# Recurrent layer in two halves of tokens, output projection of the first half beside the second, residual added by accumulating DMA

## The chip, the cores and the metric

The kernel runs on all 8 cores of one Trainium2 chip, each core with its own 2048 tokens of a sequence (and 128 warm-up tokens ahead of them), with no traffic between the cores. The metric is device time in microseconds of the slowest core. Below, PE is the matmul engine (TensorE), DVE is VectorE, ACT is ScalarE, POOL is GpSimd and SP is SyncE, which only issues DMAs here.

## What is computed

Two layers of a model with D = 1024. In each, `x = x + s * silu(ffn(layernorm(x)))`, where s comes from a mixing branch. The change touches only the second layer, and of the first only where its result x1 is stored:

```python
# layer 1, xn = layernorm(x1)
i_raw, f_raw, g_raw = xn @ Wi, xn @ Wf, xn @ Wg
i_raw, f_raw = causal_conv4(i_raw), causal_conv4(f_raw)
f = sigmoid(f_raw); i = silu(i_raw) * (1 - f)
h[t] = f[t] * h[t-1] + i[t]                    # over tokens
o = h * rsqrt(mean(h*h) + eps) * gnw * silu(g_raw)
s = o @ Wo
# mixture of experts, top 2 of 8
gates = top2(softmax(xn @ Wg_e)) / sum
m = sum over the 2 experts of gate * (xn @ We[e] + be[e])
y = x1 + s * silu(m)
```

## The kernel before, in words

Every engine has its program written by hand (`sp_program`, `act_program`, `dve_program`, `pool_program`, `pe_program`); the order of the work is the order of the code, and the engines meet at semaphores.

Layer 0 ends with tiles of 128 tokens of x1: `x1_add` (L1247) adds x to them in SBUF by an accumulating DMA that POOL issues, and `x1_store` (L415) writes them to `x1_scr` in HBM. The normalized tokens go to `xn1_d` (rows, for the experts) and, transposed, to the SBUF tile `xn1T`.

Layer 1's recurrent part is cut into NG = 40 steps, one for a block m of 128 channels (8 of them) and a group g of tokens. Group 0 is the warm-up of 128 tokens (a short step, without gate and output), groups 1 to 4 have 512 tokens (full steps). Step k has m = k // 5 and g = k % 5: all tokens of one channel block, then the next block. For each step:

- PE, `l1_mm` (L1550): 8 matmuls for i, 8 for f, 8 for g (none in a short step), three steps ahead of the scan. The weights come by `wim_load` (L445) into four buffers `wim`, three loads of 256 KB for each m.
- ACT: `raw_in` (L750), `tap_i`, `tap_f` (L769, L778), `i_silu` (L786), `f_tanh` (L793), `g_silu` (L803), `h_square` (L811).
- DVE: three taps of `conv` for i and for f (L1054), `gate_scan` (L1065, L1068, the scan L1076, the copy of the last state L1079) and `gated` (L1088), which writes the gated output into a small ring, `slg`.
- SP, `o_store` (L463): the 128 KB of a full step go to `o_d` in HBM. `g_silu` waits until the store of three outputs ago has landed, since it reuses that buffer.
- PE, `rms_mm` (L1564): sums the squares of each token into one PSUM bank, over all channels.

From step 10 on PE also runs the experts' 39 blocks of 128 sorted tokens (`expert`, L1592 and L1596), one in a short step and three in a full one, so in steps 10 to 24. Block b's tokens come by `xs_load` (L473, a transposing DMA); the result goes through `y_evac` (L818) and `y_store` (L823) to `ys_d`. Ahead of them stand the routing, the scatter of the tokens (`xs_d`, L1322) and the load of the experts' weights (`wec`, 16 MB, L1281).

After the last block: POOL's `gather` (L1345) fetches the two experts' rows of each of 16 token tiles (2 x 512 KB a tile, into `mo` and into one of four buffers `gb`), `g_scale` (L829, ACT) and `combine` (L1174, DVE) join them, `m_silu` (L833) follows. A gather of tile T waits for combine(T - 4). At step S1 = 26 SP loads `wo1_sb` (2 MB) and then the parts of `oT`, the outputs of all channels, back from `o_d` (L524, 512 KB for each m; five at once, the others as they come).

After step 39 and the last `oT` part, PE runs the output projection (L1637): for each of 16 tiles two groups of 8 matmuls, in three pairs of PSUM banks. DVE multiplies each group with the token's factor and `mo` (L1202), POOL adds x1 (L1355) from `x1r`, which SP loads from `x1_scr` (L550), and SP stores the tile of y (L553, L556).

## Time and profile before

| what | us |
| --- | --- |
| time, median of 3 runs | 1764.05 (1763.43 to 1822.95) |
| the profiled execution | 1755.85 |
| its span on the slowest core (core 4), on which all rows below are read | 1754.3 |
| spans of the other cores | 1718.9 to 1750.3 |
| share of the span: PE, DVE, ACT, POOL busy | 69%, 70%, 48%, 27% |

The shares are averages over stages of different kinds; what bounds a stage is read from a window of it, or from the chain of waits that ended last.

### The profile page before, as it was taken

The page shows a single profiled execution, that of the slowest core. Times are in us where ns is not written, and L with a number is a line of the kernel's source. Part 1 is how long each engine was busy: PE and PEld are TensorE (multiplying, and loading weights), DVE is VectorE, ACT ScalarE, POOL GpSimd, SP SyncE. Part 2 cuts the span into 40 slices and gives each one's busy share as a digit, 9 for nine tenths or more (in the row PEclk, how much of TensorE's full clock was granted, in tenths as well). Part 3 has the DMA queues.
Part 4 walks back from the last instruction along what each step waited for, and adds up shares of the span by engine and source line. Part 5 has one row for each costly group of instructions (what it writes and reads, how often), then busy time and mean ns, then how long its engine had stood idle before and what let it go on. Part 6 is the DMA issues. An engine that isn't in the chain of part 4 may idle for free.

```text
span 1754.3 us, 22852 instructions; the slowest of 8 cores (1718.9 to 1754.3 us)
## 1 busy us (share of the span) xinstructions
PE 1211.8 (69%) x5827; PEld 553.8 (32%) x5827; DVE 1223.5 (70%) x1640; ACT 833.4 (48%) x1743; POOL 471.6 (27%) x358
## 2 busy tenths in 40 slices
PE   1046557656453587999999999756489999946458
PEld 1022223222221233444444444323133344412223
DVE  6678999897774585988888887468533334448953
ACT  2167767776753222554554545435233344437720
POOL 3122222222221122334334343417200000023326
PEclk9977788777676888999999999987678899978769
DMA  9757777789985497598988978999945464575547
GB/s 191 168 141 170 165 192 178 175 182 206 196 189 125 91 165 123 115 189 177 201 185 188 201 165 177 202 302 343 221 101 138 102 163 129 141 241 180 168 132 270
DMA packets 341042, 310.88 MB, mean 177 GB/s; under 512 B 270236, under 2 KB 278828, under 8 KB 339572
## 3 DMA queue, kind: packets, MB, share of 16 engines
q1 hardware_dynamic: 311716, 201.91, 48.7%
q0 software_dynamic: 17968, 87.07, 22.9%
q10 hardware_dynamic: 11232, 20.45, 3.5%
q8 instruction: 52, 0.85, 0.2%
q14 instruction: 74, 0.61, 0.1%
HBM read 197.25 MB, written 108.27 MB: 174 GB/s over the span
## 4 chain that ended last, share of the span: by engine, by line
PE 35%; DVE 20%; DMA 14%; issue 13%; ACT 7%; SPq 6%; POOL 3%; DVEq 1%; ACTq 0%; POOLq 0%
PE pp L1596 8%; PE pp L1384 5%; PE pp L1453 5%; PE pp L1455 4%; DVE uam L941 4%; PE pp L1550 4%; DVE ubuf L956 4%; PE pp L1474 3%; PE pp L1637 3%; SPq L493 3%; ACT qn_bf L639 3%; POOL xs_d L1322 2%; DMA ubuf<-wg_nat 2%; DVE uam L947 2%; DVE usc L944 2%
## 5 line engine op out<-in xcount | busy, mean ns | idle before, releaser
L1231 POOL TENSOR_TENSOR ubig<-ubig,usc 128x1024 bf16<-128x1024 bf16 (+1 forms) x136 | 251.2, 1850 | 688.6 <-DVE ubig L959 688.6
L1453 PE MATMUL pp<-wgT,xqT 128*128 128x512 bf16 (+1 forms) x816 | 292.3, 366 | 52.5 <-DVE ubuf L936 28.1
L1455 PE MATMUL pp<-wuT,xqT 128*128 128x512 bf16 (+1 forms) x816 | 291.2, 366 | 0.0
L1550 PE MATMUL pp<-xn1T,wim 128*128 128x512 bf16 (+1 forms) x896 | 212.1, 399 | 114.4 <-ACT slg L803 98.4
L566 ACT ACTIVATE ubig<-ubuf 128x1024 bf16<-128x1024 f32 (+1 forms) x136 | 142.8, 1050 | 250.7 <-DVE ubuf L949 207.5
L1381 PE MATMUL pp<-bias,sel 65*128 65x512 bf16 x102 | 46.3, 454 | 259.2 <-ACT qn_bf L639 149.0
L941 DVE TENSOR_REDUCE uam<-ubuf 128x64 f32<-128x1024 f32 (+1 forms) x136 | 157.7, 1160 | 73.1 <-ACT ubuf L689 22.5
L1474 PE MATMUL pp<-wdT,hqT 128*128 128x512 bf16 x748 | 174.5, 387 | 20.3 <-DMA wdT<-wdq_d 11.7
L949 DVE TENSOR_TENSOR ubuf<-ubuf,uam 128x1024 f32<-128x1024 f32 (+1 forms) x136 | 164.8, 1212 | 14.9 <-DVE uam L947 0.9
L959 DVE SCALAR_TENSOR_TENSOR ubig<-ubig,ubuf 128x1024 bf16<-128x1024 bf16 (+1 forms) x136 | 162.6, 1196 | 14.5 <-DVE ubuf L956 0.5
L1054 DVE SCALAR_TENSOR_TENSOR ci<-rawi,conv_i_sb,ci 128x512 f32<-128x512 f32 (+1 forms) x120 | 80.4, 670 | 115.5 <-ACT ci L769 106.4
L1596 PE MATMUL pp<-wec,xsT 128*128 x624 | 160.5, 404 | 0.0
L1550 PEld LDWEIGHTS pp<-xn1T,wim 128*128 128x128 bf16 x896 | 88.5, 107 | 228.0 <-issue 173.3
L956 DVE SCALAR_TENSOR_TENSOR ubuf<-ubig,ubuf 128x1024 f32<-128x1024 bf16 (+1 forms) x136 | 160.0, 1176 | 0.0
L696 ACT ACTIVATE ubuf<-pp 128x512 f32<-128x512 f32 x102 | 56.9, 562 | 155.7 <-PE pp L1455 141.8
L1453 PEld LDWEIGHTS pp<-wgT,xqT 128*128 128x128 bf16 x816 | 80.7, 99 | 144.0 <-issue 64.2
L818 ACT ACTIVATE ysh<-pp 128x512 f32<-128x512 f32 x78 | 46.6, 598 | 147.6 <-PE pp L1596 118.9
L1345 POOL DMA_INDIRECT mo<-ys_d,idx x16 | 17.9, 1120 | 367.0 <-DMA ys_d<-ysh 287.8
L1474 PEld LDWEIGHTS pp<-wdT,hqT 128*128 128x128 bf16 x748 | 73.3, 99 | 108.2 <-issue 29.5
L1455 PEld LDWEIGHTS pp<-wuT,xqT 128*128 128x128 bf16 x816 | 80.6, 99 | 83.9 <-issue 4.1
L936 DVE TENSOR_TENSOR ubuf<-ubuf,pp 128x512 f32<-128x512 f32 x102 | 62.8, 638 | 61.4 <-ACT ubuf L696 61.2
L1384 PE MATMUL pp<-wq_sb,xnT 128*128 128x512 bf16 x272 | 100.8, 537 | 0.0
(213 smaller groups left out, 1876.8 us busy)
## 6 DMA issues: line engine op xcount, KB each, us to landing
ys_d<-ysh ACTq DMA_DIRECT2D x78, 256.0 KB, 3.3
xbuf<-xin SPq DMA_DIRECT2D x34, 512.0 KB, 5.7
weE_d<-WeE POOLq DMA_DIRECT2D x32, 512.0 KB, 8.4
wec<-weE_d POOLq DMA_DIRECT2D x8, 2048.0 KB
ubuf<-wg_nat SPq DMA_DIRECT2D x22, 512.0 KB, 4.4
ubuf<-wu_nat SPq DMA_DIRECT2D x22, 512.0 KB, 4.0
xs_d<-wgT SPq DMA_DIRECT2D x13, 768.0 KB, 5.3
s_scr<-s_t SPq DMA_DIRECT2D x17, 512.0 KB, 5.8
```

Source lines behind the costliest of these rows:

```text
L566: e.activation(out=ubig[i % R][:, 0:width(i)], in_=ubuf[i % R][:, 0:width(i)], func=AF.Abs, scale=BIGK).then_inc(sm("u_big"), 1)
L941: inc(e.tensor_reduce(out=uam[r][:, 0:nb], in_=blocks(ubuf[r][:, 0:F], 16), axis=AX.X, op=ALU.max, apply_absolute_value=True))
L949: e.tensor_tensor(out=blocks(ubuf[r][:, 0:F], 16), in0=blocks(ubuf[r][:, 0:F], 16), in1=each16(uam[r], nb), op=ALU.mult).then_inc(sm("u_no ...
L956: inc(e.scalar_tensor_tensor(out=ubuf[r][:, 0:F], in0=ubig[r][:, 0:F], scalar=BIGMIN, in1=ubuf[r][:, 0:F], op0=ALU.max, op1=ALU.subtract))
L959: e.scalar_tensor_tensor(out=ubig[r][:, 0:F], in0=ubig[r][:, 0:F], scalar=BIGMIN, in1=ubuf[r][:, 0:F], op0=ALU.max, op1=ALU.subtract).then ...
L1231: e.tensor_tensor(out=out, in0=out, in1=each16(usc[r], nb), op=ALU.mult).then_inc(sm("u_full"), 1)
L1384: ins = e.matmul(out[:], lhs[:, 128 * k:128 * (k + 1)], w[:, D * k + 512 * n:D * k + 512 * (n + 1)], start=False, stop=(k == KC - 1))
L1453: e.matmul(pp[2 * (s % 3)][:, 0:n], lhs, wgT[:, IFF * k + o:IFF * k + o + n], start=(k == 0), stop=(k == KC - 1))
L1455: ins = e.matmul(pp[2 * (s % 3) + 1][:, 0:n], lhs, wuT[:, IFF * k + o:IFF * k + o + n], start=(k == 0), stop=(k == KC - 1))
L1474: ins = e.matmul(pp[d_bank(t) + n][:], hqT[t % HR][:, 128 * k:128 * (k + 1)], wdT[:, D * k + 512 * n:D * k + 512 * (n + 1)], start=(k == 0 ...
L1550: ins = e.matmul(pp[bank][:, 0:gn], wim[q % 4][:, 128 * c:128 * (c + 1)], xn1T[:, TP * c + go:TP * c + go + gn], start=(c == 0), stop=(c = ...
L1596: ins = e.matmul(pp[6 + n][:], xsT[b % 3][:, 128 * c:128 * (c + 1)], wec[c][:, bass.ds(at_n, 512)], start=False, stop=(c == KC - 1))
```

## The change

1. The steps are ordered in two halves: STEPS has (m, g) for g = 0, 1, 2 of all eight m (24 steps, 8 of them short), then g = 3, 4 of all m (16 full steps). The scan's state at the end of group 2 is kept for each m (`hc`), and so are the last three columns of the raw projections (`halo`). The weights of each m are loaded twice, in 16 sets of three.
2. The experts' blocks start at step 13 rather than 10 and so end at step SE = 27. Eight outputs rather than seven find a buffer ahead of the experts (three `slg`, five halves of `xsT`).
3. From step KD = 28 on `gated` writes into `oT` directly; `o_store` is left out. `gated(28)` waits for the experts' last block, since `oT` lies over their weights. `g_silu` then waits for `gated`, no longer for a store.
4. `wo1_sb` is loaded at step 29, and the stored part of `oT` at step 30 by two DMAs (2 MB and 0.5 MB), both issued by ACT.
5. The sums of squares are read in two halves. PE runs the output projection `wo(T)` of tiles 0 to 7 in steps 32 to 39, one tile a step, all in one pair of banks (6, 7), and that of tiles 8 to 15 after step 39. DVE's `y_mul(T)` of tiles 0 to 6 stands in steps 33 to 39.
6. `gb` has eight buffers, four of them over the first half of `xn1T`, which is split in two tiles for it. `combine` of tiles 0 to 8 stands in steps 31 to 39.
7. x1 is stored to y itself. At the end POOL adds each finished tile to y in HBM by an accumulating DMA; `x1_scr`, `x1r`, POOL's adds and SP's stores of y are left out. After the DMA of tile T follows the gather of tile T + 8.

```diff
@@ sp_program, x1_store @@
-            e.dma_start(out=x1_scr[128 * t:128 * (t + 1), :], in_=s_tile(t)[:]).then_inc(sm("x1_st%d" % (t % 2)), 16)
+            if t >= 1:
+                e.dma_start(out=yout[128 * (t - 1):128 * t, :], in_=s_tile(t)[:]).then_inc(sm("x1_st%d" % (t % 2)), 16)
@@ build_program @@
+    STEPS = [(m, g) for part in ((0, 1, 2), (3, 4)) for m in range(KC) for g in part]
+    FULL = [g > 0 for m, g in STEPS]
...
-    S0 = 10
+    S0 = 13
...
-    S1 = max(k for k in BLK if BLK[k]) + 2
-    SG = S1 + 1
+    SE = max(k for k in BLK if BLK[k])
+    KD = SE + 1
+    JD = o_count(KD - 1)
+    S1 = SE + 2
+    SG = SE + 3
+    WO0 = SG + 2
+    TH = NTM // 2
...
     def scales_at(s):
-        return [T for T in range(NTM) if SG + 3 * T // 4 == s]
+        return [s - SG] if 0 <= s - SG < NTM else []
...
+    def y_bank(T):
+        return YB[2] if T < TH else YB[(T - TH) % 3]
@@ sp_program @@
-            if s == S1:
-                e.wait_ge(sm("e_mm"), 2 * NBLK)
-                e.wait_ge(sm("wo_c"), 16 * 4)
-                e.dma_start(out=wo1_sb[:], in_=wo1_d[:]).then_inc(sm("wo1_ld"), 16)
-                for c in range((S1 - 1) // 5):
-                    oT_load(c)
@@ act_program @@
-            if j >= 7:
+            if j >= JD + 3:
+                e.wait_ge(sm("o_full"), j - 2)
+            elif j >= NX:
                 e.wait_ge(sm("o_st%d" % (j % 3)), 16 * (j // 3))
...
+        def oT_load(c0, c1, o):
+            src = o_d.rearrange("(c p) t -> p c t", p=128)[:, c0:c1, o:o + T_MAIN // 2]
+            dst = blocks(oT[:, :], T_MAIN)[:, c0:c1, o:o + T_MAIN // 2]
+            e.dma_start(out=dst, in_=src).then_inc(sm("oT_ld"), 16)
...
+            if s == S1:
+                e.wait_ge(sm("e_mm"), 2 * NBLK)
+                e.wait_ge(sm("wo_c"), 16 * 4)
+                e.dma_start(out=wo1_sb[:], in_=wo1_d[:]).then_inc(sm("wo1_ld"), 16)
+            if s == S1 + 1:
+                o_stored(e, 2 * KC)
+                oT_load(0, KC, 0)
+                o_stored(e, JD)
+                oT_load(0, (KD - NHALF) // 2, T_MAIN // 2)
+            if s == SG:
+                rms_sqrt(0)
@@ dve_program @@
+            if k == KD:
+                e.wait_ge(sm("e_mm"), 2 * NBLK)
...
-            e.scalar_tensor_tensor(out=o_buf(j), in0=ci[k % 2][:], scalar=ngnw[:, m:m + 1], in1=o_buf(j),
+            e.scalar_tensor_tensor(out=o_dst(k), in0=ci[k % 2][:], scalar=ngnw[:, m:m + 1], in1=o_buf(j),
...
+        def y_mul(T):
+            e.wait_ge(sm("rms_ms"), 2 if T < TH else 4)
+            e.wait_ge(sm("mo_silu"), T + 1)
+            for n in range(2):
+                dst = mo[:, D * T + 512 * n:D * T + 512 * (n + 1)]
+                e.wait_ge(sm("s1_mm"), 2 * T + n + 1)
+                e.scalar_tensor_tensor(out=dst, in0=pp[y_bank(T) + n][:], scalar=rmsv[:, T:T + 1], in1=dst,
+                                       op0=ALU.mult, op1=ALU.mult).then_inc(sm("y_mul"), 1)
...
             for T in scales_at(s - 1):
                 combine(T)
...
+            for T in scales_at(s - 3):
+                y_mul(T)
@@ pool_program @@
-        for T in range(NTM):
+        for T in range(TH):
             gather(T)
         for T in range(NTM):
-            at_ = mo[:, D * T:D * (T + 1)]
             e.wait_ge(sm("y_mul"), 2 * (T + 1))
-            e.wait_ge(sm("xd_ld%d" % (T % 4)), 16 * (T // 4 + 1))
-            e.tensor_tensor(out=at_, in0=at_, in1=x1r[T % 4][:], op=ALU.add).then_inc(sm("y_full"), 1)
+            e.dma_start(out=yout[128 * T:128 * (T + 1), :], in_=mo[:, D * T:D * (T + 1)],
+                        accum_op=ALU.add).then_inc(sm("y_st"), 16)
+            if T + TH < NTM:
+                gather(T + TH)
@@ pe_program @@
+        def wo(T):
+            if T == 0:
+                e.wait_ge(sm("oT_ld"), 32)
+                e.wait_ge(sm("wo1_ld"), 16)
+                e.wait_ge(sm("ev"), 2 * NBLK)
+            if T == TH:
+                e.wait_ge(sm("o_full"), 4 * KC)
+                e.wait_ge(sm("i_raw"), NG)
+                e.wait_ge(sm("f_raw"), NG)
+            for n in range(2):
+                if T < TH:
+                    wt(e, "y_mul", 2 * (T - 1) + n + 1)
+                elif T >= TH + 2:
+                    e.wait_ge(sm("y_mul"), 2 * (T - 3) + n + 1)
...
+            if s == NG - 1:
+                rms_mm(NG - 1)
+            if 0 <= s - WO0 < TH:
+                wo(s - WO0)
+        for T in range(NG - WO0, NTM):
+            wo(T)
```

On PE, from the last experts' steps to the end, the order before is this (L1550 is `l1_mm`, L1564 `rms_mm`, L1637 the output projection; `wo_sb` stands for the tile wo1_sb):

```order
L1564 MATMUL pp<-onesb,sqb 128x1 x4
L1550 MATMUL pp<-xn1T,wim 128x512 x24
L1564 MATMUL pp<-onesb,sqb 128x1 x4
L1550 MATMUL pp<-xn1T,wim 128x512 x32
L1564 MATMUL pp<-onesb,sqb 128x1 x16
L1637 MATMUL pp<-wo_sb,oT 128x512 x256
```

And in the changed kernel, the last rows of PE (L1619 is `l1_mm`, L1636 `rms_mm`, L1690 the output projection):

```order
L1690 MATMUL pp<-wo_sb,oT 128x512 x16
L1619 MATMUL pp<-xn1Tb,wim 128x512 x16
L1636 MATMUL pp<-onesb,sqb 128x1 x4
L1619 MATMUL pp<-xn1Tb,wim 128x512 x8
L1690 MATMUL pp<-wo_sb,oT 128x512 x16
L1636 MATMUL pp<-onesb,sqb 128x1 x4
L1690 MATMUL pp<-wo_sb,oT 128x512 x16
L1636 MATMUL pp<-onesb,sqb 128x1 x4
L1690 MATMUL pp<-wo_sb,oT 128x512 x16
L1636 MATMUL pp<-onesb,sqb 128x1 x8
L1690 MATMUL pp<-wo_sb,oT 128x512 x144
```

Of the 256 matmuls of the projection, 112 (seven tiles) stand ahead of the last sum of squares and 144 (nine tiles) behind it.

On DVE, one step near the end before (L1054 conv, L1174 combine):

```order
L1065 SCALAR_TENSOR_TENSOR ci0<-cf0,ci0 128x512
L1068 TENSOR_SCALAR cf0<-cf0 128x512
L1076 SCALAR_TENSOR_TENSOR ci0<-cf0,hc,ci0 128x512
L1079 COPY hc<-ci0 128x1
L1088 SCALAR_TENSOR_TENSOR slg0<-ci0,ngnw,slg0 128x512
L1054 SCALAR_TENSOR_TENSOR cf1<-rawf1,conv_f_sb,cf1 128x512 x3
L1174 SCALAR_TENSOR_TENSOR mo<-gb2,al2,mo 128x1024
```

And now (L1134 is `gated`, L1220 `combine`, L1240 `y_mul`):

```order
L1104 SCALAR_TENSOR_TENSOR ci0<-cf0,ci0 128x512
L1107 TENSOR_SCALAR cf0<-cf0 128x512
L1119 SCALAR_TENSOR_TENSOR ci0<-cf0,hc,ci0 128x512
L1123 COPY hc<-ci0 128x1
L1134 SCALAR_TENSOR_TENSOR oT<-ci0,ngnw,slg1 128x512
L1093 SCALAR_TENSOR_TENSOR cf1<-rawf1,conv_f_sb,cf1 128x512 x3
L1220 SCALAR_TENSOR_TENSOR mo<-gb5,al2,mo 128x1024
L1240 SCALAR_TENSOR_TENSOR mo<-pp6,rmsv,mo 128x512
L1240 SCALAR_TENSOR_TENSOR mo<-pp7,rmsv,mo 128x512
L1093 SCALAR_TENSOR_TENSOR ci0<-rawi0,conv_i_sb,ci0 128x512 x3
```

The gated output goes to `oT`, and two multiplications of the output have joined the step.

## Rows read from the trace of the kernel before

**Rows 1.** Windows: experts, steps after them, output projection.

```profile
core 4: us, PE busy (x) PEld busy (x) DVE busy (x) ACT busy (x) POOL busy (x), PEclk, DMA share, GB/s
1275.00:1537.00 262.00, 240.87 (x1069) 104.76 (x1068) 102.07 (x168) 107.17 (x216) 0.00 (x0) 0.90 0.50 128
1537.00:1689.00 152.00, 65.06 (x324) 28.70 (x323) 111.93 (x168) 90.58 (x157) 37.11 (x32) 0.73 0.55 178
1689.00:1747.00 58.00, 57.39 (x256) 25.41 (x256) 23.76 (x32) 0.00 (x0) 35.33 (x15) 0.96 0.79 264
```

**Rows 2.** Chain that ended last: start, length, what.

```profile
1233.34 17.64 DMA xs_d<-wec,idx
1251.64 21.47 DMA wec<-weE_d
...
1553.92 22.62 DMA o_d<-slg
...
1681.50 1.92 DMA o_d<-slg
1683.53 4.73 DMA oT<-o_d
1688.97 57.43 PE pp L1637 x256
```

**Rows 3.** Timeline of SP at the experts' end: start, length, what.

```profile
1549.49 0.64 SPq L537 DMA_DIRECT2D wo_sb<-wo_d  x1
1550.33 3.48 SPq L524 DMA_DIRECT2D oT<-o_d  x5
1553.92 38.05 SPq L463 DMA_DIRECT2D o_d<-slg  x4
```

**Rows 4.** Timeline of DVE: the stall, full steps, first and last multiplications of the output.

```profile
1578.45 0.69 DVE L1065 SCALAR_TENSOR_TENSOR ci<-cf,ci 128x512 f32<-128x512 f32 x1 [19.56 <-ACT cf L793]
...
1657.62 2.46 DVE L1054 SCALAR_TENSOR_TENSOR ci<-rawi,conv_i_sb,ci 128x512 f32<-128x512 f32 x3
...
1665.91 2.47 DVE L1174 SCALAR_TENSOR_TENSOR mo<-gb,al,mo 128x1024 f32<-128x1024 f32 x2
1668.31 2.45 DVE L1054 SCALAR_TENSOR_TENSOR ci<-rawi,conv_i_sb,ci 128x512 f32<-128x512 f32 x3
...
1692.65 0.75 DVE L1202 SCALAR_TENSOR_TENSOR mo<-pp,rmsv,mo 128x512 f32<-128x512 f32 x1 [8.00 <-PE pp L1637]
1694.70 0.75 DVE L1202 SCALAR_TENSOR_TENSOR mo<-pp,rmsv,mo 128x512 f32<-128x512 f32 x1 [1.30 <-PE pp L1637]
...
1746.50 0.75 DVE L1202 SCALAR_TENSOR_TENSOR mo<-pp,rmsv,mo 128x512 f32<-128x512 f32 x1 [0.97 <-PE pp L1637]
```

**Rows 5.** DMAs of 1150 to 1275 us: all bytes, then the loads of the projection weights.

```profile
DMA packets 14030, 35.41 MB, mean 283 GB/s; under 512 B 4180, under 2 KB 5204, under 8 KB 14020
...
wim<-wifg_d SPq DMA_DIRECT2D x6, 256.0 KB
```

**Rows 6.** Timeline of PE: first expert, last experts, a short and a full step.

```profile
1274.61 0.59 PE L1592 MATMUL pp<-be_rep,ohm 128*128 128x512 bf16 x1 [16.97 <-issue]
...
1534.76 1.89 PE L1596 MATMUL pp<-wec,xsT 128*128 x8
...
1550.22 0.61 PE L1550 MATMUL pp<-xn1T,wim 128*128 128x128 bf16 x8 [0.83 <-DMA wim<-wifg_d]
...
1600.63 5.34 PE L1550 MATMUL pp<-xn1T,wim 128*128 128x512 bf16 x24
```

**Rows 7.** Waits of PE, 1270 to 1540 us: total, times, longest.

```profile
PE pp L1550 <- ACT slg L803: 18.7, 9, 2.2
```

**Rows 8.** DMAs of 1533 to 1580 us: GB/s in 40 slices.

```profile
GB/s 120 333 0 0 401 45 0 21 216 237 101 272 281 286 303 249 317 321 340 363 322 335 359 300 363 248 345 359 331 352 335 342 338 339 290 168 53 0 0 7
```

**Rows 9.** DMAs of 512 KB: the store of y, and L1247, the accumulate of x1.

```profile
y<-mo SPq DMA_DIRECT2D x16, 512.0 KB, 6.7
...
DMA to landing us min/median/max: 5.7/8.2/12.3
```

More of the change, by code:

```diff
@@ L222, in build_program @@
     free_group("D")
[L223 removed]
+    gb2 = [alloc("F", "gb%d" % i, (128, D)) for i in range(4, 8)]
     gap1 = alloc("F", "gap1", (128, KC * TP - 8 * D), BF16)
@@ L528, in sp_program @@
             nb = blocks_at(s + 1)
-            if s + 3 < NG and (s + 3) % 5 == 4:
-                for q in range(3 * ((s + 3) // 5) + 4, 3 * ((s + 3) // 5) + 7):
+            if 0 <= s + 3 < NG and WLAST[WSET[s + 3]] == s + 3:
+                for q in range(3 * WSET[s + 3] + 4, 3 * WSET[s + 3] + 7):
                     wim_load(q)
@@ L870, in act_program @@
                 m_silu(T)
-        e.wait_ge(sm("rms_ms"), 1)
-        e.activation(out=rmsv[:], in_=rmsv[:], func=AF.Sqrt).then_inc(sm("rms_sd"), 1)
-        for T in range(max(scales_at(NG - 3)) + 1, NTM):
-            m_silu(T)
+            if s == S1:
[9 more added lines that the diff above has]
+                rms_sqrt(0)
+        rms_sqrt(1)
+        for T in range(NG - SG, NTM):
+            g_scale(T)
+            m_silu(T - 2)
+        m_silu(NTM - 2)
+        m_silu(NTM - 1)
     def dve_program(e):
@@ L1601, in expert @@
                 e.free_register(reg)
+        def wo(T):
[12 more added lines that the diff above has]
+                    e.wait_ge(sm("y_mul"), 2 * (T - 3) + n + 1)
+                for c in range(KC):
+                    ins = e.matmul(pp[y_bank(T) + n][:],
+                                   oT[:, T_MAIN * c + 128 * T:T_MAIN * c + 128 * (T + 1)],
+                                   wo1_sb[:, D * c + 512 * n:D * c + 512 * (n + 1)],
+                                   start=(c == 0), stop=(c == KC - 1))
+                ins.then_inc(sm("s1_mm"), 1)
         z_late(NT - 6)
```

241 lines of the change are left out of this document (126 added, 115 removed).

## The prediction

> **What bounds the kernel now.** I read the windows first, since the shares of the whole span mix three stages of layer 1 [rows 1]. From 1275 to 1537 us PE is busy for 240.87 of 262 us with the experts and the projections of the steps. From 1537 to 1689 PE is busy for 65 of 152 us and DVE for 112: the remaining steps are DVE's. From 1689 to 1747 PE is busy for 57.39 of 58 us with the output projection, and DVE for 24. So a stage with an idle PE is followed by one in which PE works alone. The chain of waits [rows 2] shows three pieces there that the change touches: 22.62 us for a store of an output, 1.92 + 4.73 us for the last store and its way back into `oT`, and 57.43 us for 256 matmuls. The timeline of SP [rows 3] shows why the first is long: the store issued at 1553.92 stands on SP's queue behind 2 MB of `wo1_sb` and five loads of `oT`. `g_silu` waits for it, and DVE stands idle for 19.56 us behind ACT until 1578.45 [rows 4]. Ahead of the experts the queues are full (35.41 MB in 125 us [rows 5]), and PE waits 17 us for the first block, to 1274.6 [rows 6].
>
> **Before the experts.** The first 13 steps hold the same 8 full steps as the first 10 did, and three more short ones. A short step has a quarter of the columns and no gated output, so it costs DVE at most half of a full one's 8.29 us (worked out below), 12 us for three. PE waits idle for 17 us there [rows 6], so I cost this work at nothing; without that cover it would be 12 us. Their weights are another matter. In this window six loads of `wim` are issued [rows 5]; in the new order the sets of steps 2, 5, 8, 11 and 14 are loaded in it, 15 loads. Nine loads of 256 KB are 2.36 MB, at 283 GB/s [rows 5] 8.3 us. The chain in that stretch is a DMA that waits its turn (the scatter 17.64 us, then the experts' weights 21.47 us [rows 2]). The transposing loads of the first three blocks are issued behind the eighth output, about 8 us later than now by the two extra short steps ahead of it. I take the 8.3 us in full; the bounds are 0 (a gap elsewhere in the queues takes the loads) and 15 (the late transposes add to it). Experts start at 1274.6 + 8.3 = 1282.9.
>
> **The experts' stage.** It has the same 39 blocks. The steps projected in it are 16 to 30 instead of 13 to 27: one short step fewer (16 matmuls, 1.2 us, as eight take 0.61) and one full one more (24 in 5.3 us [rows 6]), +4.1 us. In nine steps PE waits some 2.1 us for `g_silu` behind the first block's copy [rows 7], which needs a full step after a full one; now there are ten: +2.1. The last experts end at 1536.6 [rows 6]; now 1536.6 + 8.3 + 6.2 = 1551.1.
>
> **The steps after the experts, on DVE.** `gated(28)` waits for the last block, so DVE stands at 28 of 39 when it is released, and 11 full steps remain. Behind the wait are queued that multiplication (0.7) and conv f of step 29 (2.4), for which ACT's tanh waits: 3.1 us. The step: 1657.62 to 1668.31 is one with two combines [rows 4]; less 2 x 1.2 us it is 8.29 us, of which 4.8 are the taps and 3.5 the gate, scan and output.
> Release and first taps: 3.1. Ten steps of 8.29: 82.9. Gate and output of step 39: 3.5. Eight combines ahead of it: 9.6. Six tiles of y in it, 12 multiplications of 0.75 us [rows 4]: 9.0. Together 108.1, so the last output is in `oT` at 1659.2, against 1681.5 now [rows 2].
> The stall of 19.56 us does not stand in this sum. It goes because no store is waited for after step 28, and the loads stand on ACT's queue. What is late next is the data of `wo(0)`. After the release 8 gathers (8 MB), `wo1_sb` (2 MB) and `oT` (2.5 MB) are fetched, 12.5 MB at some 335 GB/s, as in the full slices [rows 8]: 37 us, over 41 us after the release, as the first gather starts 4 us behind it. DVE asks for y of tile 0 some 48 us after the release, and PE needs 3.5 to 7 us for it. So nothing is lost by a few us only; I price it at 0, with 10 us as the other bound, the projections queued behind `wo(0)` on PE being then late for ACT and DVE too.
> PE has 40 matmuls for a step of about 11 us. At full clock these are 8.7 us and hidden; at the lower of its two levels 17.
>
> **The tail.** Behind the last output DVE has one combine (1.2) and y of tile 6 (first half 0.75), and PE waits with tile 7 for that: 1661.2. Then nine tiles, 18 groups. The first comes 3.68 us after PE's start (1688.97 to 1692.65, twice the time of the later ones, so at the lower clock level), the second 2.05, the others (1746.50 - 1694.70) / 30 = 1.73 [rows 2, 4]: 3.7 + 2.1 + 16 x 1.73 = 33.5, and 0.75 for the last multiplication: 1695.4. Before, this stands at 1747.3. The square root and the second `combine` of the tail lie beside PE's first groups, as they fit in 5 us.
> Then the accumulating DMA. Before, adding, storing and ending take 1754.3 - 1747.3 = 7.0 us. The only accumulating DMA in the trace is that of x1 into SBUF: 5.7, 8.2 or 12.3 us to landing [rows 9]; one into HBM is not in it. I take the median and 1 us for the end: 9.2, with 6.7 and 13.3 as bounds. End at 1704.6. POOL's adds (35.33 us for 15, [rows 1]), x1's loads and y's stores lie beside PE now but for the last tile's, so leaving them out gives nothing more.
>
> **The sum.** 1754.3 - 1704.6 = 49.7 us, say 50. By parts: the last output is there 22.3 us earlier (the stall and the shorter rest, less 14.5 of shift); PE starts 2.0 us behind it instead of 7.5, +5.5; seven tiles of projection lie beside the steps, 58.3 - 34.2 = +24.1; the landing is slower, -2.2. The profiled execution was 1755.85, so it would be about 1706; it lies 8 us under the median of the runs shown, and I take the same difference from that: 1764 - 50 = 1714.
> The Trainium skill has a rule that speaks against the last edit. In "Collectives: The Full Stack", under "The bandwidth ceiling: the fold count and why AG ≠ RS ≠ AR", it says that an add in the DMA engines costs no cycles of its own but needs two source reads, and halves the rate where reads are the limit. The trace shows an accumulate of 512 KB at 8.2 us and a store at 6.7 [rows 9], which neither confirms nor excludes a halved rate. By the rule a tile moves 1.05 MB in 3.46 us, 303 GB/s, against 264 measured in the projection's window [rows 1]: 0.5 us more a tile for nine tiles, and the result would be 1718 instead of 1714.
>
> **The rivals.**
> *The transfers are late for tile 0.* If 12.5 MB drain at 264 GB/s, the mean of the projection's window [rows 1], rather than 335, `oT` lands 4 + 47 = 51 us after the release, where PE needs it by 41 to 44; PE, ACT and DVE stand for some 10 us: 1724. For it: eight gathers are in flight at once instead of four, and the first of ACT's loads is issued behind them. Against: the slices [rows 8] hold 335 once gathers and loads overlap.
> *The accumulates don't overlap.* If each holds the queue for its whole 8.2 us, the last eight tiles come at 8.2 us instead of 3.46: +38, 1752, no change that can be told. With 12.3 us each it is 8 x 8.84 = 71 us more: 1785, slower than before. The mechanism is POOL's one queue, and it decides from 3.46 us a tile on; past 9.7 us a tile the kernel is slower than before. For it: `x1_add` is never issued before the last has landed, so the trace shows no overlap. Against: the slices [rows 8] hold 335 GB/s with gathers of that same queue in flight.
> *The projection beside the steps slows them.* At the lower clock 40 matmuls of 0.43 us (twice 5.2 / 24) take 17.3 us in a step of 11. Eight steps of 6.4 more: 51 us, 1765, and the change doesn't do what it says. For it: the granted clock was 0.73 in this stage [rows 1]. Against: PE idles more than half of that stage, and where it had work at 1600.63 24 matmuls took 5.34 us [rows 6].
>
> **How the numbers follow.** A measurement of this kernel tells about 2% from no change, here 1728.8 and 1799.3. The forecast has 0.68, late transfers 0.14, accumulates at their median landing 0.09 and at the longest 0.04, a slow PE 0.05. Faster is the forecast (all but 0.02 of it) and the late transfers but for 0.03: 0.66 + 0.11, and 0.04 for accumulates that overlap in part: 0.81. Slower is the longest landing: 0.04. The rest, 0.15, is no change. The forecast's own range goes from 1714 - 8.3 - 2.5 = 1703 to 1714 + 7 + 10 = 1731; with a few us for what the steps may gain below and half of the accumulates' case above, I give 1699 to 1744.
>
> **What would show it right or wrong.** Right: no wait of ACT for a store of an output after the experts; full steps of about 11 us on DVE from `wo(0)` on, without an idle time over 2 us; 112 matmuls of the projection beside them; from the last scan to the end some 45 us. Wrong: DVE waiting for PE in steps 33 to 36 (late transfers, or a slow PE by the granted clock); y's DMAs landing later and later over the last eight tiles; the first expert block later than 1290; `gated(28)` held long before the last block, which would say that DVE lost more of its lead than I count.

## The result, and the profile after

The median went from 1764.05 us to 1737.9 us (1725.73 to 1751.22). The ratio of after to before is 0.9859, with a 95% interval of 0.9816 to 0.9901. The direction was forecast, the size was not: 1714 would have been a ratio of 0.972. The time lies within the range of 1699 to 1744, but of the gain of 50 us half came (by the ratio, 1.4% of 1764.05 or 25 us). That is less than the 2% from which the prediction counts a difference as one that can be told; it had given such an outcome 0.15. Some executions show a lower granted clock and a longer time on one die: the medians include them, the ratios and the means over executions do not.

The windows of core 1, the slowest of the profiled execution, at the borders of its stages (the same view as [rows 1]: experts, rest of the steps, projection alone, end; the execution took 1725.73 us, its span is 1724.2):

```profile
core 1: us, PE busy (x) PEld busy (x) DVE busy (x) ACT busy (x) POOL busy (x), PEclk, DMA share, GB/s
1295.00:1553.00 258.00, 233.16 (x1075) 103.32 (x1076) 100.92 (x166) 108.65 (x222) 0.00 (x0) 0.95 0.55 140
1553.00:1674.00 121.00, 85.06 (x384) 36.55 (x383) 100.95 (x143) 70.36 (x122) 43.07 (x34) 0.83 0.76 207
1674.00:1705.00 31.00, 30.92 (x144) 13.78 (x141) 20.98 (x27) 16.94 (x17) 13.13 (x13) 1.00 1.02 204
1705.00:1725.00 20.00, 0.00 (x0) 0.00 (x0) 0.75 (x1) 0.00 (x0) 0.85 (x1) 0.63 0.69 105
```

What the change is for happened. 152 us of steps became 121, and 58 us of PE alone became 31. Two things were not forecast: a last stage of 20 us in which only DMA works, and the wait that the chain of waits shows where the stores of [rows 2] stood (these are its longest pieces behind the experts; start, us, what):

```profile
1574.92 32.16 DMA oT<-o_d
1607.43 5.40 PE pp L1690 x16
1667.62 6.02 PE pp L1690 x16
1673.81 31.12 PE pp L1690 x144
```

The timeline of ACT's queue, in place of [rows 3], shows when those loads are issued: `wo1_sb` one step earlier than `oT`.

```profile
1565.62 0.33 ACTq L900 DMA_DIRECT2D wo_sb<-wo_d  x1
1574.35 0.38 ACTq L855 DMA_DIRECT2D oT<-o_d  x1
1574.92 1.07 ACTq L855 DMA_DIRECT2D oT<-o_d  x1
```

DVE's timeline, in place of [rows 4], gives the release by the last block, the first y multiplication, y multiplications in two full steps, and the last one:

```profile
1553.41 0.75 DVE L1134 SCALAR_TENSOR_TENSOR oT<-ci,ngnw,slg 128x512 bf16<-128x512 f32 x1 [1.61 <-PE pp L1668]
...
1611.11 0.75 DVE L1240 SCALAR_TENSOR_TENSOR mo<-pp,rmsv,mo 128x512 f32<-128x512 f32 x1 [9.42 <-PE pp L1690]
...
1655.92 1.40 DVE L1240 SCALAR_TENSOR_TENSOR mo<-pp,rmsv,mo 128x512 f32<-128x512 f32 x2
...
1666.73 1.40 DVE L1240 SCALAR_TENSOR_TENSOR mo<-pp,rmsv,mo 128x512 f32<-128x512 f32 x2
...
1705.03 0.75 DVE L1240 SCALAR_TENSOR_TENSOR mo<-pp,rmsv,mo 128x512 f32<-128x512 f32 x1 [0.97 <-PE pp L1690]
```

The stall of 19.56 us is gone, the full step takes 10.8 us with its combine and y, and DVE waits 9.42 us for `wo(0)`. PE's row behind that is a wait of 14.05 us for `oT`:

```profile
1607.43 5.40 PE L1690 MATMUL pp<-wo_sb,oT 128*128 128x512 bf16 x16 [14.05 <-DMA oT<-o_d]
```

The DMA view of 1555 to 1612 us tells why (GB/s in 40 slices, then issues with KB each and median us to landing):

```profile
GB/s 197 88 116 216 253 338 309 302 276 302 348 310 303 322 286 289 335 308 306 308 319 316 305 346 321 329 318 348 384 315 302 310 341 410 423 342 142 6 0 0
DMA packets 5227, 15.80 MB, mean 277 GB/s; under 512 B 478, under 2 KB 478, under 8 KB 5095
...
wim<-wifg_d SPq DMA_DIRECT2D x9, 256.0 KB
...
oT<-o_d ACTq DMA_DIRECT2D x1, 2048.0 KB, 28.7
oT<-o_d ACTq DMA_DIRECT2D x1, 512.0 KB, 32.2
mo<-ys_d,idx POOLq DMA_INDIRECT x8, 22.8
gb<-ys_d,idx POOLq DMA_INDIRECT x8, 23.8
```

15.8 MB pass, not the 12.5 MB of my count. The count took 512 KB for 0.5 MB, so that its own gathers and loads are 13.1 MB, and it left out the weights for the next steps (nine loads, 2.36 MB). The full slices hold some 310 GB/s. And the tail, 1670 to 1725 us:

```profile
DMA packets 2452, 8.96 MB, mean 163 GB/s; under 512 B 272, under 2 KB 272, under 8 KB 2448
...
q0 software_dynamic: 2448, 8.91, 88.5%
...
y<-mo POOLq DMA_DIRECT2D x10, 512.0 KB, 14.1
mo<-ys_d,idx POOLq DMA_INDIRECT x3, 10.4
gb<-ys_d,idx POOLq DMA_INDIRECT x3, 11.7
```

Here the engines of the DMA are busy for 88.5% and move 163 GB/s: half of what the same engines move ahead of it. An output DMA takes 14.1 us from issue to landing, not 8.2, and the last one ends 18.4 us behind the last multiplication.

Core by core the stages vary, and executions of one kernel differ by up to 43 us on a core (core 1 of the kernel after took 1724.2 us in the profiled execution and 1681.0 in a2_after). So I read the same five stages off the timelines of all eight cores, in two executions of the kernel before (the profiled one and b1_before) and four of the kernel after (with a1_after, a2_after, a3_after). "Last scan" is the start of DVE's last scan. The means, in us:

| stage | before | after | difference | forecast difference |
|---|---|---|---|---|
| layer 1's first matmul to first expert block | 138.3 | 146.5 | +8.2 | +8.3 |
| experts | 250.4 | 253.9 | +3.5 | +6.2 |
| experts' end to last scan | 139.7 | 115.4 | -24.3 | -36.6 |
| last scan to last y multiplication | 67.0 | 36.5 | -30.5 | -29.6 |
| to the end of the span | 7.0 | 13.4 | +6.4 | +2.2 |
| sum | | | -36.7 | -49.5 |

The forecast's differences are those of core 4, whose stage of steps was 142.5 us, 2.8 above the mean. The last scan starts 2.2 us ahead of the end of the last output, of which the prediction speaks. So its durations for the last three stages are 105.9 us (115.4 found), 38.4 (36.5) and 9.2 (13.4).

### The profile page after: what moved, and what is told of

Same layout as the page of the kernel before. It is cut to its first block, busy times and chain, and to the rows that moved or that the text cites. A ratio compares the mean times of both kernels' runs of the same rounds, so it can differ in the third digit from the quotient of the medians.

```text
span 1724.2 us, 22915 instructions; the slowest of 8 cores (1695.8 to 1724.2 us)
## 1 busy us (share of the span) xinstructions
PE 1206.7 (70%) x5828; PEld 551.2 (32%) x5828; DVE 1223.9 (71%) x1642; ACT 840.8 (49%) x1762; POOL 452.4 (26%) x358
## 4 chain that ended last, share of the span: by engine, by line
PE 31%; DVE 25%; issue 15%; DMA 12%; ACT 7%; SPq 4%; another core or an unknown queue 2%; DVEq 1%; POOL 1%; ACTq 1%; POOLq 0%
PE pp L1668 6%; DVE uam L980 5%; PE pp L1522 5%; PE pp L1524 5%; DVE ubuf L995 4%; PE pp L1619 4%; PE pp L1543 3%; PE pp L1453 3%; PE pp L1690 3%; ACT qn_bf L640 2%; DVE uam L986 2%; DVE usc L983 2%; DMA ubuf<-wg_nat 2%; DMA ys_d<-ysh 2%; DMA s_scr<-s_t 2%
## 5 line engine op out<-in xcount | busy, mean ns | idle before, releaser
L980 DVE TENSOR_REDUCE uam<-ubuf 128x64 f32<-128x1024 f32 (+1 forms) x136 | 157.9, 1161 | 79.5 <-DMA ubuf<-wd_nat 24.3
L998 DVE SCALAR_TENSOR_TENSOR ubig<-ubig,ubuf 128x1024 bf16<-128x1024 bf16 (+1 forms) x136 | 163.8, 1204 | 14.5 <-DVE ubuf L995 0.5
L1619 PE MATMUL pp<-xn1Ta,wim 128*128 128x512 bf16 (+1 forms) x512 | 116.6, 386 | 58.9 <-ACT slg L819 23.7
L1668 PE MATMUL pp<-wec,xsT 128*128 x624 | 151.9, 387 | 0.0
L697 ACT ACTIVATE ubuf<-pp 128x512 f32<-128x512 f32 x102 | 56.8, 562 | 145.7 <-PE pp L1524 132.3
L1522 PEld LDWEIGHTS pp<-wgT,xqT 128*128 128x128 bf16 x816 | 80.8, 99 | 142.4 <-issue 63.0
L1619 PE MATMUL pp<-xn1Tb,wim 128*128 128x512 bf16 x384 | 96.6, 408 | 24.9 <-ACT slg L819 21.3
L1413 POOL DMA_INDIRECT mo<-ys_d,idx x16 | 21.9, 1370 | 301.2 <-DMA ys_d<-ysh 297.1
L1450 PEld LDWEIGHTS pp<-bias,sel 65*128 65x128 bf16 x102 | 10.9, 107 | 279.6 <-issue 272.0
```

The source lines that it names most:

```text
L980: inc(e.tensor_reduce(out=uam[r][:, 0:nb], in_=blocks(ubuf[r][:, 0:F], 16), axis=AX.X, op=ALU.max, apply_absolute_value=True))
L998: e.scalar_tensor_tensor(out=ubig[r][:, 0:F], in0=ubig[r][:, 0:F], scalar=BIGMIN, in1=ubuf[r][:, 0:F], op0=ALU.max, op1=ALU.subtract).then ...
L1522: e.matmul(pp[2 * (s % 3)][:, 0:n], lhs, wgT[:, IFF * k + o:IFF * k + o + n], start=(k == 0), stop=(k == KC - 1))
L1619: ins = e.matmul(pp[bank][:, 0:gn], wim[q % 4][:, 128 * c:128 * (c + 1)], xn1_cols(go, gn)[:, c, :], start=(c == 0), stop=(c == KC - 1))
L1668: ins = e.matmul(pp[6 + n][:], xsT[b % 3][:, 128 * c:128 * (c + 1)], wec[c][:, bass.ds(at_n, 512)], start=False, stop=(c == KC - 1))
```

## The experiments

**The controls.** b1_before and a1_after are the two kernels again.

> The kernel before, unchanged, so that its per-core milestones are known in a second execution. If layer 1 starts later in the kernel after because of the change (x1 written to the output tensor instead of a scratch one), the mean start over the cores stays at about 1134 us here, with cores between 1128 and 1139, and the kernel after again shows about 1144. If the ten microseconds are only spread between executions, the mean start moves here too, by 5 us or more, on some cores.

> The kernel after, unchanged. My theory for the missing 24 us: 9 of the end (accumulating DMAs land 18 instead of 9 us behind the last multiply), 9 of the wait for the first projection's operands, the rest from a later start of layer 1. If these belong to the change, the same stall of 8 to 11 us at the first projection and ends of 11 to 18 us show again on all cores, and the ratio is again 0.982 to 0.990. The rival, that layer 1's later start is spread between executions: the starts differ by core from those of the first profile by 5 us or more while the stall and the end stay.

Layer 1 started at 1136.9 us on the mean of the cores in b1_before and at 1134.5 in a1_after, where the first profile of the kernel after had 1144.2. So that later start of ten microseconds was spread between executions, not the tensor x1 is written to. The stall at the first y multiplication was there again on all cores, at 6.6 to 8.5 us a little under the 8 to 11 expected. The ends were 10.5 to 14.5 us (11 to 18 expected), the ratio 0.9873 (0.9765 to 0.9982).

**The accumulate taken away.**

```diff
-            e.dma_start(out=yout[128 * T:128 * (T + 1), :], in_=mo[:, D * T:D * (T + 1)],
-                        accum_op=ALU.add).then_inc(sm("y_st"), 16)
+            e.dma_start(out=yout[128 * T:128 * (T + 1), :], in_=mo[:, D * T:D * (T + 1)]).then_inc(sm("y_st"), 16)
```

> The 16 output DMAs store plainly instead of adding (x1 is left out of the result). If the accumulate is what makes the end long: landings of about 6 us at the median as for plain stores of 512 KB, the end 7 to 9 us instead of 11 to 18 on each core, total 7 to 9 us less than a1_after. If instead the late gathers on the same queue crowd the output DMAs, whatever their kind: the end stays over 11 us and the total within 3 us of a1_after. The spread-of-layer-1 rival says nothing here.

The end fell to 6.9 us on all eight cores, and nothing else moved (steps 115.1, tail 36.4). So the accumulate makes the end long. But gathers ran beside these stores as well; the next question was whether an accumulate alone is slow, or only beside gathers.

**The overlap undone.** All of the projection and its y multiplications behind the steps, all gathers ahead of the output DMAs (the lines on PE and GpSimd; DVE's are moved alike).

```diff
-            if 0 <= s - WO0 < TH:
-                wo(s - WO0)
-        for T in range(NG - WO0, NTM):
+        for T in range(NTM):
             wo(T)
...
-        for T in range(TH):
+        for T in range(NTM):
             gather(T)
```

> The first half's eight projections and y multiplies are no longer done beside the steps of the second half but all behind them; the gathers are issued ahead of all output DMAs. If the overlap is what gains, as forecast: steps from the experts' end to the last scan 105 to 108 us (no stall for oT), and last scan to last multiply 36.4 + 7 x 3.45 to 3.9 = 60 to 64 us, so mean span 10 to 20 us above a1_after's 1701. Rival (the overlap is worth little, because the stall for oT eats it): within 8 us of it. Accumulating DMAs of 16 tiles at 3.5 us each would also show whether their backlog grows: end over 20 us if they can't keep up with 3.5 us a tile, 10 to 15 if they can.

The steps took 97.6 us on the mean and the tail 61.3, the mean span was 1706.2. Of the steps I had expected 105 to 108: that forecast forgot that the y multiplications leave them too. Without the overlap the two stages together take 158.9 us, with it 151.9, and 142.4 in early_hold below, where the stall is gone. So the overlap is worth 16.5 us, and in the kernel after the stall eats 9.5 of them. Its end of 13.4 us instead of 9.2 eats another 4.2, so that the overlap as built leaves 2.8 us. The mean span agrees: it is 5.7 us above a1_after's 1700.6, on another chip on which the kernel before ran 2 us slower. I had expected 10 to 20; the rival, that the stall eats the overlap, said less than 8 and was right. Most of what the kernel after gains it gains without the overlap: from before's 206.7 us to no_overlap are 47.8 us. 16.6 of them are the stall behind the store on the mean of the cores (12.2 to 20.0; core 4's is that of [rows 4]). The rest, that fewer steps are left behind the experts and that the last output is neither stored nor loaded back (6.65 us, [rows 2]), was not taken apart.

The end was 9.2 us here, what I had forecast, with no gather in the tail. The windows of no_overlap's core 0 show at which price:

```profile
1650.00:1690.00 40.00, 40.00 (x187) 18.16 (x186) 24.05 (x30) 9.47 (x9) 10.27 (x12) 1.00 1.02 153
```

And the same view of the kernel before, core 4, where tiles are stored plainly and x1's tiles are loaded at the same pace:

```profile
1700.00:1740.00 40.00, 40.00 (x187) 18.12 (x186) 17.54 (x24) 0.00 (x0) 27.37 (x12) 1.00 0.93 299
```

Accumulates alone keep all 16 engines busy (share 1.02) at 153 GB/s: 0.524 MB in 3.4 us, against PE's 3.46 us a tile. They just keep up, and by this share leave nothing for anyone else. In both windows PE sets the pace; the plain traffic, a store and a load a tile, moves 299 GB/s at a share of 0.93. So a byte of an accumulate takes 2.1 times the engines' time of a plain one (1.02 / 153 against 0.93 / 299). By the rule of the Trainium skill weighed in the prediction ("Collectives: The Full Stack", "The bandwidth ceiling: the fold count and why AG ≠ RS ≠ AR"), an add needs two source reads and halves the rate where reads limit. The trace agrees with the factor of two; that reads are what limits here is not shown. I had spread its cost at 0.5 us a tile from a capacity of 264 GB/s that the gathers of the tail were not counted into.

**Gathers out of the tail.** In ahead_only the gathers from tile 8 on are issued two tiles earlier, behind the combine that frees their buffer.

```diff
-        for T in range(TH):
+        for T in range(TH + 2):
             gather(T)
...
-            if T + TH < NTM:
-                gather(T + TH)
+            if T + TH + 2 < NTM:
+                gather(T + TH + 2)
```

> The kernel after with only the gathers two tiles earlier. By my theory: steps still 114 to 117 with the stall for oT of 8 to 10 us, end 9 to 10 us on every core (against 11 to 18), mean span 3 to 6 us under the kernel after. By the rival: no change of the end.

The ends were 9.0 to 10.6 us on all cores, mean 9.8 against 13.4, and steps and tail stayed at 118.0 and 36.6. So the backlog is accumulates and gathers together: accumulates alone fit, and so do gathers beside plain stores. The mean span (1710.1) was not 3 to 6 us lower, as expected, but higher than a1_after's; this chip's kernel before also ran some 14 us above that one's, so the span can't be read across chips.

**x1 added in SBUF for the last eight tiles.** The other cure: GpSimd adds and SyncE stores plainly.

```diff
+        for T in range(TH, NTM):
+            at_ = mo[:, D * T:D * (T + 1)]
+            e.wait_ge(sm("y_mul"), 2 * (T + 1))
+            e.wait_ge(sm("wim_ld%d" % (T % 4)), 192 + 16 * (T // 4 - 1))
+            e.tensor_tensor(out=at_, in0=at_, in1=gb[T % 8][:], op=ALU.add).then_inc(sm("y_full"), 1)
```

> early_oT and in addition: for the last eight tiles GpSimd adds x1 in SBUF (2.35 us a tile, x1 loaded back from the output tensor into free gather buffers) and SyncE stores plainly; the first eight still accumulate. My theory (backlog of accumulating DMAs at the tail): ends of 7.0 us on every core as in the kernel before, against 11 to 15 in early_oT, steps about 110 us, so 5 us less than early_oT and 9 to 11 less than the kernel after, ratio to before about 0.98. Rival (POOL at 2.35 + its waits becomes the tail's bound, or the x1 loads land late into the gathers): tail from last scan to last multiply stays 36.4, but ends over 10 us.

By its stages it gave nothing over early_oT (below): the last three are 163.6 us together against 159.9. The ends fell to 7.9 to 10.7 us, but the tail rose from 36.4 to 43.3, which neither theory said. Core 0's timeline of ACT names it: the scaling of tiles 14 and 15 waits for their gathers.

```profile
1668.31 1.15 ACT L856 ACTIVATE mo<-mo,al 128x1024 f32<-128x1024 f32 x1 [8.17 <-DMA gb<-ys_d,idx]
1679.38 1.15 ACT L856 ACTIVATE mo<-mo,al 128x1024 f32<-128x1024 f32 x1 [8.98 <-DMA gb<-ys_d,idx]
```

The eight loads of x1 came on top of the same gathers; a gather landed 15.9 us behind its issue at the median there, against 11.7 in the kernel after.

**The loads of `oT`.** First the load of the first half one step earlier, with a semaphore of its own, so that `wo(0)` no longer waits for the second half; then with the gathers of tiles 4 to 7 held behind it as well.

```diff
                 e.dma_start(out=wo1_sb[:], in_=wo1_d[:]).then_inc(sm("wo1_ld"), 16)
-            if s == S1 + 1:
                 o_stored(e, 2 * KC)
                 oT_load(0, KC, 0)
+            if s == S1 + 1:
                 o_stored(e, JD)
-                oT_load(0, (KD - NHALF) // 2, T_MAIN // 2)
+                oT_load(0, (KD - NHALF) // 2, T_MAIN // 2, "oT_ld2")
...
             if T == 0:
-                e.wait_ge(sm("oT_ld"), 32)
+                e.wait_ge(sm("oT_ld"), 16)
...
             if T == TH:
+                e.wait_ge(sm("oT_ld2"), 16)
...
+                e.wait_ge(sm("wo1_ld"), 16)
+                e.wait_ge(sm("oT_ld"), 16)
                 e.wait_ge(sm("i_mm"), NHALF)
```

(The last three lines are in `gather`, for T == 4, and only in early_hold.)

> Only the load of the first half of oT is issued one step earlier, right behind Wo's load, and the second half has a semaphore of its own that the second half's projection waits for. If the first projection waits because its load is issued too late into a busy DMA: the stall on DVE at the first y multiply falls from 9.4 us to 0 to 2 us, and the total by 7 to 9 us. If the DMA's throughput is the limit (Wo, oT, 16 gathers and 9 weight loads together), the load lands only 0 to 3 us earlier than before and the total moves by less than 3 us. A third outcome, the gain given back at the tail because tile 8's gathers come no earlier: stall gone, total within 3 us.

> early_oT, and the gathers of tiles 4 to 7 (4 MB) wait until Wo and the first half of oT have landed. If the loads of oT take 32 to 38 us from issue because the gathers share the DMA with them: they fall to about 22 to 25 us and the first y multiply waits under 1 us, steps (experts' end to last scan) 105 to 107 instead of 110. Rival (the weight loads and Wo are the crowd): landings stay over 30 us and the wait stays 2 to 6 us. Against both: late gathers could make the fourth combine wait, which would show as a wait of GpSimd's gathers on DVE or ACT.

Issued 8.2 us earlier, the first half of `oT` landed after 32 to 38 us instead of 25 to 29. Counted from the experts' end that is no earlier at all: 47.7 us on the mean of the cores, 47.9 in a1_after (read there from a semaphore that both halves share). The steps gained 5 us (110.3 on the mean), and DVE still waited up to 6.1 us. What they gained is the other part of the edit: in a1_after `wo(0)` waits for the second half too, which lands at 52.1 us, and starts at 52.5; in early_oT it starts at 48.0. So the rival was right that throughput is the limit. The ratio, 0.9888 (0.9806 to 0.997), can't be told from a1_after's. With the gathers held, `oT` landed after 22 to 26 us, at 37.6 from the experts' end, well ahead of DVE's request at about 49. Core 0 of early_oT, then of early_hold:

```profile
oT<-o_d ACTq DMA_DIRECT2D x1, 2048.0 KB, 37.6
...
oT<-o_d ACTq DMA_DIRECT2D x1, 2048.0 KB, 25.5
```

The steps took 105.9 us, as the forecast without a stall, and in core 0's timeline of DVE in early_hold the first y multiplications run on with no wait in front:

```profile
1576.74 1.40 DVE L1240 SCALAR_TENSOR_TENSOR mo<-pp,rmsv,mo 128x512 f32<-128x512 f32 x2
1587.55 1.40 DVE L1240 SCALAR_TENSOR_TENSOR mo<-pp,rmsv,mo 128x512 f32<-128x512 f32 x2
```

**Why the experts start later.** tiny_wim takes the bytes of nine weight loads away; the few_we pair takes away some 11 MB of the expert weights in both kernels.

```diff
+            wd = 64 if 9 <= q < 18 else D
-            e.dma_start(out=wim[q % 4][:], in_=wifg_d[128 * m:128 * (m + 1), D * w:D * (w + 1)]).then_inc(
+            e.dma_start(out=wim[q % 4][:, 0:wd], in_=wifg_d[128 * m:128 * (m + 1), D * w:D * w + wd]).then_inc(
```

> Nine of the layer-1 weight loads ahead of the experts (numbers 9 to 17) bring 64 of 1024 columns, 2.2 MB less; stale columns are used in their place, so part of the projections is left out. If the experts start later because the extra weight bytes stand ahead of their weights in a busy DMA (my term of 8.3 us): start of layer 1 to first expert 145.8 on the mean of the kernel after falls to 138 to 140, as before. Rival (a longer row of steps ahead of the experts, 13 instead of 10): it stays at 144 or above.

> The kernel after with 10.5 MB less of expert weights brought ahead of the experts (of six chunks only the first expert's eighth; all blocks then use the first expert's weights, the rest is left out). If the stretch from 1205 to 1240 us in which TensorE, DVE and ScalarE of cores 5 to 7 stand without any recorded wait comes from the crowded DMA: it is gone on all cores, and the start of layer 1 to the first expert is bound by the 13 steps, with PE's idle time ahead of the first expert under 5 us, 130 to 138 us on all cores. If it has another cause (the scatter's own 32 DMAs on GpSimd): it shows again on cores 5 to 7, 10 us or more over the others.

> The same left out of the kernel before. Its 10 steps ahead of the experts instead of 13 would make the first expert start 10 us or more ahead of few_we_after's, measured from layer 1's start, if the steps bind there: 118 to 128 us. Then the later expert start of the kernel after (145 to 148 against 137 to 140) is in part its longer row of steps, which the starved cores show in full. If only DMA bytes bind, the two are within 4 us of each other.

Eight cores have to be told apart here. In each execution one to three of them go through the stretch described below; on the others, from layer 1's first matmul to the first expert, the kernel before takes 136.3 us, the kernel after 142.2, tiny_wim 138.9. So the bytes are 3.3 us of it (one execution, five such cores; over all eight cores tiny_wim's mean is 146.7, where I had set 144 as the sign of the row of steps, but three of them go through the stretch). few_we_before took 123.0 us on its six undisturbed cores, few_we_after 138.0 on four (two were hit in full, two in part). So the 13 steps are 15 us longer than the 10, and in the kernel before 13 us of that row lay hidden behind the expert weights. In the kernel after the row (138.0 us) is as long as the 136.3 us that the kernel before needs in all, and any delay in it now delays the experts.

**The stretch in which three engines stand.** few_we did not remove it. Core 7 of a2_after, windows (PE busy in the first column, GpSimd in the fifth):

```profile
1205.00:1220.00 15.00, 8.88 (x45) 3.82 (x46) 12.96 (x22) 5.56 (x12) 12.04 (x11) 0.81 1.00 318
1220.00:1235.00 15.00, 3.22 (x6) 0.52 (x5) 1.72 (x4) 0.00 (x0) 11.76 (x13) 0.50 1.02 336
```

and PE's timeline in it, one matmul at a time, with no releaser for the idle time ("issue"):

```profile
1225.33 0.59 PE L1619 MATMUL pp<-xn1Ta,wim 128*128 128x512 bf16 x1 [2.32 <-issue]
1228.65 0.59 PE L1619 MATMUL pp<-xn1Ta,wim 128*128 128x512 bf16 x1 [2.73 <-issue]
1231.79 0.58 PE L1619 MATMUL pp<-xn1Ta,wim 128*128 128x512 bf16 x1 [2.55 <-issue]
```

It comes and goes with GpSimd's 32 indirect DMAs that scatter the token rows. direct_after and direct_before write them directly, paced_after splits them in two.

```diff
-            for dst in (idx1, idx2):
-                e.indirect_dma_start(out=xs_d[:, :], out_offset=bass.IndirectOffsetOnAxis(ap=dst[:, T:T + 1], axis=0),
+            for r in (128 * T, 128 * (T + NTM)):
+                e.dma_start(out=xs_d[r:r + 128, :],
```

> The kernel after, unchanged, as the control of this chip: layer 1's start to first expert 139 to 144 us on most cores and 150 to 163 on one to three of them, end 11 to 18, wait for oT 8 to 10 us, ratio to before 0.982 to 0.990.

> The 32 indirect scatters of token rows write 128 rows each directly, in token order (the sorting of tokens by expert is left out; bytes, queue and count stay). If the indirect DMAs make the stretch in which the engines stand: it is gone on every core, start of layer 1 to first expert lies between 135 and 143 us on all eight, and the slowest core is within 10 to 12 us of the mean as in the kernel before, the total 8 to 12 us under a2_after. If the DMA's load or the HBM of certain cores makes it: one to three cores still take 150 us or more.

> The second 16 scatters wait until the first 16 have landed. If the stretch comes from many outstanding scatters: it is shorter or gone (gaps of PE without a recorded wait sum to under 15 us on every core). If each indirect DMA disturbs by itself, it stays; and the experts of all cores start 3 to 8 us later, since the scatters end later.

> The same direct writes in the kernel before. If the stretch comes from the indirect DMAs, start of layer 1 to first expert is 135 to 138 us on all cores (bound by the expert weights), and the slowest core gains 5 us or less, since in the kernel before the 122 us of its ten steps lay 15 us under that bound. By the other theory 147 still shows on one to three cores.

With direct writes no core shows the stretch. Core 7 of direct_after:

```profile
1205.00:1220.00 15.00, 10.03 (x54) 4.86 (x55) 12.50 (x24) 7.89 (x20) 0.00 (x0) 0.71 1.02 381
1220.00:1235.00 15.00, 7.09 (x40) 3.28 (x38) 12.88 (x27) 8.15 (x21) 0.00 (x0) 0.77 1.00 308
```

The start of layer 1 to the first expert was 138.0 to 145.7 us on all eight cores (135 to 143 expected), against 137.9 to 158.1 in a2_after. That the total gains is not shown: the slowest core took 1711.7 us against 1716.8 on the mean of the executions, where 8 to 12 were expected, but the single ones spread from 1708.8 to 1728.3 in a2_after, and the ratios are 0.9761 and 0.9772. (This control came out lower than I had set, 0.982 to 0.990, with an interval of 0.9666 to 0.9878.) In direct_before it was 126.4 to 138.8, mean 133.8 against 138.3; the bound of 135 us at least that I expected did not hold. paced_after did not remove the stretch but moved it, to about 1258 to 1273 us on two cores, and made it shorter: PE's idle times over 1.4 us in it sum to 7.5 us on core 5 and 4.8 on core 7, against 22.2 on core 7 of a2_after. Its experts started 6 us later on the mean (151.4 against 145.6), as its scatters end later. That is one execution, so whether the number of scatters in flight matters stays open. The stretch belongs to the indirect DMAs, and not to the load of the DMA: in few_we_after it came at a DMA share of 0.6, in direct_after a share of 1.0 came without it. What in them holds the other engines up is not shown; the direct ones are also issued in 17 us instead of some 45.

On the cores that it hits, layer 1's start to first expert is 157.4 us in the kernel after (9 of 32 cores), 15 us over the others, and 146.8 in the kernel before (3 of 16), 10 us over the others: the slack of the shorter row is gone. Of the 8.2 us between the means of this stage the cores not hit give 5.9 (142.2 and 136.3), the stretch the other 2.3. In all four profiled executions of the kernel after the slowest core is one that was hit.

**Both late terms removed.** hold_ahead is early_hold with the earlier gathers of ahead_only. It was timed twice, the second time on one chip with the kernel after.

> early_hold, and every gather from tile 8 on is issued two tiles earlier (behind the combine that frees its buffer instead of behind the store of a later tile), so that none runs in the tail. My theory, that the accumulating DMAs keep up with 3.5 us a tile when no gathers share the DMA (end 9.2 us in no_overlap) and fall behind when they do (11 to 18): end 9 to 10 us on every core, steps 105 to 107, tail from last scan to last multiply 36.4, mean span 1686 to 1690, about 14 us under the kernel after; ratio to before 0.970 to 0.978. Rival (the backlog comes from the accumulates alone, no_overlap only had its first tiles earlier): ends stay at 12 to 15 and the mean at 1692.

> The kernel after, unchanged, on the chip of the next run: ratio to before 0.977 to 0.990, steps from the experts' end to the last scan 115, end 12 to 15 on the mean of the cores.

> hold_ahead again (Wo and oT one step earlier, gathers 4 to 7 behind them, later gathers two tiles earlier). From the stages: steps 106, end 9.9, so 12 us under the kernel after on the mean of the cores and about as much on the slowest, 1 of 3 us less or more by which core the stretch ahead of the experts hits; ratio to before 0.970 to 0.980. If another wait had taken their place, the mean span would be within 4 us of a3_after's.

The first time the ratio was 0.9735 (0.9684 to 0.9787). On the common chip: 0.9751 (0.9708 to 0.9794) for hold_ahead2, median 1717.07 us, and 0.983 (0.977 to 0.9891) for a3_after, median 1728.19. The stages were 106.0 us of steps, 36.5 of tail and 9.9 to the end, against 115.7, 36.6 and 13.4. On the mean of the cores over the executions it is 17.0 us below the kernel after (1692.1 against 1709.1; 12 expected), on the slowest 13.7 (1710.0 against 1723.7). It beats the kernel before in both comparisons. Against the kernel after the two intervals just overlap; that it is the faster rests on the stages, 13.2 us in all.

## Why the prediction was right or wrong

- *Before the experts*: +8.3 forecast, +8.2 found, for another reason, so the agreement is luck. "I cost this work at nothing" is the step that failed. The 17 us of PE's idle time [rows 6] are the longest of 16 cores in two executions; ten others had 9 to 16, five had less than 1. The row of steps grew by 15 us, and the cover was 13 (136.3 less 123.0). The nine loads, costed at 8.3, are worth 3.3.
- *The experts' stage*: +6.2 forecast, +3.5 found; not taken apart.
- *The steps*: the count of DVE's work is right (105.9 forecast, 105.9 in early_hold), and so is the time at which DVE asks for `y` of tile 0 (48 us after the release, 48.3 on core 1). That the store's wait would go was right. What failed is the term at 0, the stall for `wo(0)`. In its place the steps are 9.5 us longer than without it (9.1 to 10.1 by execution), near its other bound and near the 10 us of the rival of late transfers, to which I gave 0.14. Its count lacked the weight loads (15.8 MB passed, not 12.5), and its rate was too high (310 GB/s, not 335). The margin was a few us, so an error of a quarter in the bytes decided it. Besides, the kernel lets `wo(0)` wait for the second half of `oT`, which tiles 0 to 7 don't need and which lands 4 us behind the first.
- *The tail*: PE starts 2.0 us behind the last output, as forecast; the nine tiles took 31.2 us instead of 33.5, since PE was already at the upper clock level (1.00 in the window), and not at the lower one of [rows 2, 4].
- *The accumulating DMA*: 9.2 forecast, 13.4 found. The single DMA was sized right (9.2 in no_overlap). What failed is that I priced one DMA and not the sum: its neighbours in the tail, accumulates and gathers, need more than the 16 engines give. The rival that accumulates don't overlap was wrong in its mechanism, the queue (they land in 5.4 to 6.2 us at a pace of 3.46 in no_overlap, so they do overlap). Its point of decision, 3.46 us a tile, is near the 3.4 us for which one accumulate fills the engines.
- *Projection beside the steps slows them*: it did not (0.83 granted clock in the stage, steps at 10.8 us).
- *The sum*: the forecast and the stages differ by 12.8 us (-49.5 and -36.7). The stall is 9.5 of it, the end 4.2, core 4's steps and tail above the mean 3.9; experts and tail give back 4.6. From the mean of the cores to the time of the slowest another 7 us are missing on average over the four comparisons (ratios of 0.9859, 0.9873, 0.9772 and 0.983 are 24.9, 22.2, 40.1 and 30.0 us); how much of that is the stretch and how much the spread between executions stays open.

## What to carry to other kernels

When a stage loses its longest wait, count the bytes of every queue in the next window, those of the loads that were always there too, and hold the transfers that are needed later behind those that the next work needs. Merely issuing a load earlier into a full DMA did not bring it earlier here, and each piece of work should wait only for its own part of a load. Price a DMA by the share of the engines that it takes as well as by its time to landing: an accumulate that lands in 6 us can still fill the DMA. And a piece of work that hides behind a wait has to be measured against the least wait of all cores, not against that of the slowest.

## What the hardware showed that I had not expected

- Accumulating DMAs of 512 KB from SBUF into HBM take the 16 engines whole at 153 GB/s, half of the 299 GB/s of plain stores and loads, at the pace of one in 3.46 us, though each lands in 5.4 to 6.2 us (medians of the cores of no_overlap), against 3.1 to 4.6 for the plain stores of plain_store.
- While GpSimd issues 32 indirect scatters back to back, TensorE of one to three of eight cores runs one matmul at a time, with 1.5 to 4 us of idle time between them and no wait that the trace shows, ScalarE and DVE nearly stand (DVE up to 24.7 us), also at a DMA share of 0.6 (few_we_after). With direct DMAs in their place it does not happen.
